# Row maxima of an attention block taken over pairs of key chunks, with four queues written out without loops

### What does this kernel compute?

```python
# x: (4, 256, 128, 128); d = 32; N = 64 * 64 = 4096
out = bilinear_resize(x, 64, 64)
out = relu(bn(conv1x1(out, conv1_w), bn1_s, bn1_b))
q = conv1x1(out, q_w, q_b).reshape(B, d, N)
k = conv1x1(out, k_w, k_b).reshape(B, d, N)
v = conv1x1(out, v_w, v_b).reshape(B, 256, N)
attn = softmax(einsum('bdi,bdj->bij', q, k), axis=-1)
out = gamma * einsum('bcj,bij->bci', v, attn) + out
out = relu(bn(out, bn2_s, bn2_b))
out = bn(conv1x1(out, conv2_w), bn3_s, bn3_b)
return relu(bilinear_resize(out, 128, 128) + x)
```

### What does the change do?

In the seven blocks of a batch that follow the first, the key chunks are taken in pairs. TensorE multiplies the queries with the difference of the pair's keys (odd minus even, split in half precision in `kd`); ScalarE rectifies that product into `above`; TensorE multiplies the queries with the even chunk; one VectorE instruction adds the two and reduces the sum by maximum, which is the maximum over both chunks. The number of matmuls stays 32 a block, the reductions become 16 instructions of two operands, and 16 ScalarE instructions are new. The differences are made once a batch, beside the keys. The shared walk of SyncE, GpSimd, ScalarE and VectorE is written out in full; TensorE keeps its loops.

```diff
 EU = IT * JC
+PU = EU // 2
+JP = JC // 2
+LOWEST = -3.0e38
...
         qm = sb("qm", [3 * D, IB], F16)
+        kd = sb("kd", [3 * D, JP * IB], F16)
+        k_even = sb("k_even", [2 * D, IB])
+        k_diff = sb("k_diff", [2 * D, IB])
+        above = sb("above", [P, 2, IB])
...
-        def walk(eng, enter, block, leave, last_apart=False):
-
-
-
-            def batch(b):
+        def walk(enter, block, leave):
+
+            for b in range(B):
                 enter(b)
-                for n in range(3):
+                for n in range(NB):
                     block(b, n, n)
-                with eng.Fori(0, (NB - 4) // 2) as i:
-                    block(b, i * 2 + 3, 3)
-                    block(b, i * 2 + 4, 4)
-                block(b, NB - 1, NB - 1)
                 leave(b)
-
-            batch(0)
-            if last_apart:
-                with eng.Fori(1, B - 1) as b:
-                    batch(b)
-                batch(B - 1)
-            else:
-                with eng.Fori(1, B) as b:
-                    batch(b)
...
+
+        def maxima_before(b, n):
+
+            return b * (EU + PU * (NB - 1)) + (EU + (n - 1) * PU if not (isinstance(n, int) and n == 0) else 0)
+
+        def pairs_before(b, n):
+
+            return b * (PU * (NB - 1)) + (n - 1) * PU
...
+
+            def difference_above(b, n, u):
+
+                p = u // 2
+                act.wait_ge(above_in, pairs_before(b, n) + (p + 1))
+                if p > 1:
+                    act.wait_ge(emx_free, maxima_before(b, n) + (p - 1))
+                ops.activation(above[:, p % 2, :], (emx, wrk)[MAX_BANK[u]][:, :], ACT.Relu).then_inc(above_rdy, 1)
...
                 ps = acc[bank_of("qk", ck)]
+                if ck % 2 == 0:
+                    at_least(act, qk_done, b * NB + ck)
+                    ops.copy(k_even[:, :], ps[0:2 * D, :])
                 ops.activation(ks[0:2 * D, cs], ps[0:2 * D, :], ACT.Identity, bias=qkb[0:2 * D, :])
                 ops.activation(qs[0:2 * D, cs], ps[2 * D:4 * D, :], ACT.Identity, bias=qkb[2 * D:4 * D, :])
                 ops.activation(qs[2 * D:3 * D, cs], ps[2 * D:3 * D, :], ACT.Identity,
...
+                    if c < NB - 1:
+                        for u in EMAX_AT[t]:
+                            if u % 2 == 0:
+                                difference_above(b, n + 1, u)
                     if t + AHEAD < JT or c < NB - 1:
                         weights_of(s0 + (t + AHEAD), (t + AHEAD) % JT)
...
+            def pair_max(b, n, u):
+
+                p = u // 2
+                dve.wait_ge(emx_rdy, maxima_before(b, n) + (p + 1))
+                dve.wait_ge(above_rdy, pairs_before(b, n) + (p + 1))
+                ops.tensor_tensor_reduce(above[:, p % 2, :], (emx, wrk)[MAX_BANK[u]][:, :], above[:, p % 2, :], 1.0, LOWEST,
+                                         ALU.add, ALU.max, mx[:, p % IT, p // IT:p // IT + 1]).then_inc(emx_free, 1)
+
+            def shift(g, b, n):
+
+                dve.wait_ge(emx_free, maxima_before(b, n) + (PU if n else EU))
+                ops.reduce_max(m4, mx[:, :, 0:JP if n else JC], AX.X).then_inc(m_link, 1)
...
                 ops.tensor_copy(ks[2 * D:3 * D, cs], ks[0:D, cs])
+                if ck % 2:
+                    ops.tensor_tensor(k_diff[:, :], ps[0:2 * D, :], k_even[:, :], ALU.subtract).then_inc(kd_step, 1)
                 for t, r in ((ks, slice(D, 2 * D)), (qs, slice(2 * D, 3 * D))):
                     last = ops.scalar_tensor_tensor(t[r, cs], ps[r, :], qkb[r, :], t[r, cs], ALU.add, ALU.subtract)
                 last.then_inc(qk_done, 1)
+                if ck % 2:
+                    m, ds = ck // 2, slice(ck // 2 * IB, (ck // 2 + 1) * IB)
+                    dve.wait_ge(kd_step, (b * JP + m) * 2 + 1)
+                    ops.tensor_copy(kd[0:2 * D, ds], k_diff[:, :]).then_inc(kd_step, 1)
+                    dve.wait_ge(kd_step, (b * JP + m) * 2 + 2)
+                    ops.tensor_copy(kd[2 * D:3 * D, ds], kd[0:D, ds])
+                    ops.tensor_tensor(kd[D:2 * D, ds], k_diff[D:2 * D, :], kd[D:2 * D, ds], ALU.subtract).then_inc(kd_rdy, 1)
...
+                    units = [u for u in EMAX_AT[t] if u % 2] if more else []
+                    if units and len(EMAX_AT[t]) == 1:
+                        pair_max(b, n + 1, units[0])
...
                     if t + 2 < JT or more:
                         low_parts(s0 + (t + 2), (t + 2) % JT)
-                    if units:
-                        next_max(g + 1, units)
+                    if units and len(EMAX_AT[t]) == 2:
+                        pair_max(b, n + 1, units[0])
...
+
+            def bank_free(b, n, before):
+
+                if before is not None:
+                    p, taken = divmod(before, 2)
+                    if taken:
+                        pe.wait_ge(emx_free, maxima_before(b, n) + (p + 1))
+                    else:
+                        pe.wait_ge(above_rdy, pairs_before(b, n) + (p + 1))
+
+            def pair_unit(b, n, g, u):
+
+                p, taken = divmod(u, 2)
+                m, it = divmod(p, IT)
+                bank = (emx, wrk)[MAX_BANK[u]]
+                if u == 0:
+                    pe.wait_ge(qm_rdy, g + 1)
+                    pe.wait_ge(kd_rdy, b * JP + JP)
+                bank_free(b, n, MAX_BEFORE[u])
+                keys = ks[0:3 * D, 2 * m * IB:(2 * m + 1) * IB] if taken else kd[:, m * IB:(m + 1) * IB]
+                mm(bank[:, :], qm[:, it * P:(it + 1) * P], keys, start=True,
+                   stop=True).then_inc(emx_rdy if taken else above_in, 1)
...
-                            max_unit(g + 1, u, (emx, wrk)[MAX_BANK[u]], MAX_BEFORE[u])
+                            pair_unit(b, n + 1, g + 1, u)
...
 _last = [None, None]
 for _t in range(JT):
     _two = T_WRK[0] <= _t < T_WRK[1]
-    _k = 0 if _t == 0 else 2 if _t in (10, 12, 14, 16, 18, 24, 25) else 1
+    _k = 0 if _t == 0 else 2 if _t in (9, 12, 15, 18, 19, 24, 25) else 1
     _k = min(_k, EU - len(MAX_BANK))
+    assert _k < 2 or len(MAX_BANK) % 2 == 0
     EMAX_AT.append(range(len(MAX_BANK), len(MAX_BANK) + _k))
     for _i in range(_k):
         _b = 1 - MAX_BANK[-1] if _i == 1 or _two else 0
-        MAX_BEFORE.append(0 if _last[_b] is None else _last[_b] + 1)
+        MAX_BEFORE.append(_last[_b])
         _last[_b] = len(MAX_BANK)
         MAX_BANK.append(_b)
 assert len(MAX_BANK) == EU
```

More of the change, by code:

```diff
@@ L121, in attention_block_kernel @@
             sem(n) for n in ("qm_rdy", "emx_rdy", "emx_free", "m_link", "mt_rdy", "m_rdy"))
+        kd_step, kd_rdy, above_in, above_rdy = sem("kd_step"), sem("kd_rdy"), sem("above_in"), sem("above_rdy")
         et_rdy, p_rdy, pl_rdy, pv_done = sem("et_rdy"), sem("p_rdy"), sem("pl_rdy"), sem("pv_done")
@@ L297, in leave @@
                 pass
-            walk(sp, enter, blk, leave, last_apart=True)
+            walk(enter, blk, leave)
             for u in range(LATE, PIECES * NB * B):
@@ L405, in leave @@
                 pass
-            walk(pool, enter, blk, leave, last_apart=True)
+            walk(enter, blk, leave)
             before = LATE
@@ L552, in leave @@
                 pass
-            walk(act, enter, blk, leave, last_apart=True)
+            walk(enter, blk, leave)
             for half in range(2):
@@ L647, in _, with row_max @@
             first_down(1)
-            def row_max(g, u, bank):
-                dve.wait_ge(emx_rdy, g * EU + (u + 1))
+            def row_max(b, u, bank):
+                dve.wait_ge(emx_rdy, maxima_before(b, 0) + (u + 1))
                 ops.reduce_max(mx[:, u % IT, u // IT:u // IT + 1], bank[:, :], AX.X).then_inc(emx_free, 1)
[L653 to L660, removed]
+            def pair_max(b, n, u):
[7 more added lines that the diff above has]
+                ops.reduce_max(m4, mx[:, :, 0:JP if n else JC], AX.X).then_inc(m_link, 1)
                 dve.wait_ge(m_link, g * 4 + 1)
@@ L740, in enter @@
                     elif kind == "max":
-                        row_max(b * NB, i, first_maxima(b, i)[0])
+                        row_max(b, i, first_maxima(b, i)[0])
                         if i == EU - 1:
-                            shift(b * NB)
+                            shift(b * NB, b, 0)
                     elif kind == "bound_row":
@@ L786, in blk @@
                     if more and t == T_SHIFT:
-                        shift(g + 1)
-                    units = list(EMAX_AT[t]) if more else []
-                    if units:
-                        next_max(g + 1, units)
+                        shift(g + 1, b, n + 1)
+                    units = [u for u in EMAX_AT[t] if u % 2] if more else []
+                    if units and len(EMAX_AT[t]) == 1:
+                        pair_max(b, n + 1, units[0])
                     if t == JT - 1:
@@ L811, in leave @@
                     residual(b * NB + (NB - 1), NB - 1, half)
-            walk(dve, enter, blk, leave, last_apart=True)
+            walk(enter, blk, leave)
```

(12 more changed lines are left out.)

### What does the profiler show before the change?

The page is one execution under the profiler, slowest core; times in us unless marked ns, Lnnn a source line. Parts: engine busy times, 40 slices in busy tenths (PEclk is TensorE's granted clock), DMA queues, the critical chain, the costliest instruction groups (busy, mean ns, idle before and its releaser), DMA issues.

```text
span 2547.8 us, 53356 instructions
## 1 busy us (share of the span) xinstructions
PE 2306.3 (91%) x15914; PEld 1633.7 (64%) x15914; DVE 2072.6 (81%) x3339; ACT 1574.1 (62%) x2897; POOL 1578.1 (62%) x1537
## 2 busy tenths in 40 slices
PE   4799999899999999899999999989999999999981
PEld 2377766667566666666747666666656777666660
DVE  7777788887778888788677888878767888888879
ACT  5456666667556666666746666666665666666662
POOL 7870088788338887777823888777860444444475
PEclk8899999999999999999999999999999999999995
DMA  6320022222102222222301222222210111111123
GB/s 206 108 92 1 1 91 99 84 96 103 42 34 92 100 87 95 94 82 98 105 30 48 95 99 99 91 84 99 100 59 17 67 61 64 62 63 66 66 100 132
DMA packets 59188, 204.59 MB, mean 80 GB/s; under 512 B 8736, under 2 KB 9824, under 8 KB 58976
## 3 DMA queue, kind: packets, MB, share of 16 engines
q1 hardware_dynamic: 40544, 135.26, 16.4%
q10 hardware_dynamic: 18432, 67.12, 6.4%
HBM read 135.24 MB, written 67.11 MB: 79 GB/s over the span
## 4 chain that ended last, share of the span: by engine, by line
POOL 34%; issue 27%; PE 24%; DVE 7%; POOLq 4%; ACT 1%; DVEq 0%; ACTq 0%
POOL ct L351 5%; PE acc L1005 5%; PE acc L1007 5%; PE acc L1006 5%; POOL xin L314 4%; POOL rt L339 3%; POOL cd L346 3%; POOL rd L334 3%; POOL dd L322 3%; POOL xin L318 3%; POOL y L344 3%; PE et L883 3%; POOL xin L316 2%; POOL dd L320 2%; PE acc L931 2%
## 5 line engine op out<-in xcount | busy, mean ns | idle before, releaser
L1005 PE MATMUL acc<-vh,ph 128*128 128x257 f16 x4096 | 1122.5, 274 | 31.3 <-DVE pl L675 29.5
L1007 PE MATMUL acc<-vh,pl 128*128 128x257 f16 x4096 | 1118.1, 273 | 0.0
L1006 PE MATMUL acc<-vl,ph 128*128 128x256 f16 x4096 | 1113.0, 272 | 0.0
L424 ACT ACTIVATE ph<-et 128x512 f16<-128x512 f32 x1024 | 608.7, 594 | 577.5 <-PE et L883 560.6
L675 DVE TENSOR_TENSOR pl<-et,ph 128x512 f16<-128x512 f32 x1024 | 697.7, 682 | 106.2 <-ACT et L425 79.8
L425 ACT ACTIVATE et<-et 128x512 f32<-128x512 f32 x1024 | 606.4, 592 | 0.0
L651 DVE TENSOR_REDUCE mx<-emx 128x1 f32<-128x512 f32 x637 | 436.3, 685 | 184.3 <-PE emx L871 175.6
L1006 PEld LDWEIGHTS acc<-vl,ph 128*128 128x128 f16 x4096 | 401.8, 98 | 276.2 <-issue 22.9
L1005 PEld LDWEIGHTS acc<-vh,ph 128*128 128x128 f16 x4096 | 401.0, 98 | 106.4 <-DVE pl L675 38.5
L883 PE MATMUL et<-qs,ks 98*128 (+1 forms) x1024 | 392.0, 383 | 68.1 <-DVE pl L675 66.8
L1007 PEld LDWEIGHTS acc<-vh,pl 128*128 128x128 f16 x4096 | 396.4, 97 | 56.7
(11 more groups left out here) (118 smaller groups left out, 2500.2 us busy)
## 6 DMA issues: line engine op xcount, KB each, us to landing
xres<-in_x SPq DMA_DIRECT2D x146, 512.0 KB, 4.3
out<-xres ACTq DMA_DIRECT2D x128, 512.0 KB, 2.6
xin<-in_x SPq DMA_DIRECT2D x110, 512.0 KB, 3.7
osb<-in_L_conv_conv_w SPq DMA_DIRECT2D x1, 256.0 KB, 7.6
osb<-in_L_conv_v_w SPq DMA_DIRECT2D x1, 256.0 KB, 7.7
hbuf<-in_L_conv_conv_w SPq DMA_DIRECT2D x1, 256.0 KB, 7.5
ident<-identity SPq DMA_DIRECT2D x1, 64.0 KB, 7.7
uw<-up_weights SPq DMA_DIRECT2D x1, 64.0 KB, 2.6
```

The lines of the kernel that those rows point to most:

```text
L424: ops.activation(ph[:, t % 4, :], et[t % 2][:, :], ACT.Exp)
L1005: mm(acc[it][:, 0:C + 1], ph[:, tt % 4, pt], vh[:, tt, 0:C + 1], start=tt == 0, stop=False)
L1006: mm(acc[it][:, 0:C], ph[:, tt % 4, pt], vl[:, tt, :], start=False, stop=False)
L1007: last = mm(acc[it][:, 0:C + 1], pl[:, tt % 4, pt], vh[:, tt, 0:C + 1], start=False, stop=tt == JT - 1)
```

### How long did it take before?

| | before |
|---|---|
| time, median of 3 runs | 2550.02 us |
| time of the profiled execution | 2549.65 us |
| its span in the profile | 2547.8 us |
| mean granted TensorE clock | 0.977 |
| TensorE matmul busy | 2306.3 us, 91% |
| VectorE busy | 2072.6 us, 81% |
| ScalarE busy | 1574.1 us, 62% |
| GpSimd busy | 1578.1 us, 62% |

### Did it help?

New time over old: 0.987, so faster.

The changed kernel took 2516.28 us, the median of four runs (2512.49 to 2519.72), against 2548.95 us for the kernel before in the same comparison: a ratio of 0.987 with a 95% interval of 0.9851 to 0.9888. It is 32.7 us faster; the prediction was 2500 us, with a range of 2462 to 2542 us.

What follows compares the result with a forecast made beforehand. TensorE was taken to bound the blocks, with VectorE close behind, so only TensorE's waits could shrink. The sum was 2550 - 48 - 15 + 13 = 2500 us, with a range of 2462 to 2542 us.

Steps and rivals of the forecast that it cites:

- The loops: Where VectorE's loops turn: without loops the late copies of the queries, for which TensorE waits, go, some 15 us.
- VectorE's relief: In the blocks: with half the maxima gone, about half of TensorE's 96.3 us of waits for `pl` goes, some 48 us.
- What comes back: Key differences add VectorE instructions to each batch's first stage, and rectifications delay some exponentials: some 13 us back.
- The way to a slower time: Fused add and maximum takes over twice a reduction, say 1.6 us, giving 2615 us; chance of slower by over 0.2%: 0.12.

### Why the total was right and its terms were not

**Main cause.** The net gain came from the loops. Writing out the four queues with the maxima left as they were took 29.5 us from the time (2551.57 to 2522.08 us); the pairs beside it changed the time by no more than the runs can resolve, because they gained 36.8 us in the blocks and lost 33.5 us in the stages that make the keys. Pairs with the loops kept, with 16 memsets of 59 ns a block to carry waits, took 23 us longer than the kernel before (2574.93 us). So the two parts do not add up: written-out queues are worth 29.5 us with single maxima and 58.7 us with pairs.

**The loops: forecast 15 us, measured 29.5 us.** I had counted only what TensorE waited for the copies of the queries that VectorE issues late where its loops turn. That is half of a turn. The timeline of the kernel before at one turn, VectorE (start us, length us; idle before and its releaser):

```profile
1074.24 0.69 DVE L675 TENSOR_TENSOR pl<-et,ph 128x512 f16<-128x512 f32 x1
1078.81 0.31 DVE L679 COPY qm<-qs 96x512 f16 x1 [3.88 <-issue]
```

ScalarE:

```profile
1074.02 0.59 ACT L425 ACTIVATE et<-et 128x512 f32<-128x512 f32 x1
1077.77 0.60 ACT L424 ACTIVATE ph<-et 128x512 f16<-128x512 f32 x1 [3.16 <-issue]
```

TensorE, before and after the gap:

```profile
1075.97 0.27 PE L1005 MATMUL acc<-vh,ph 128*128 128x257 f16 x1
1076.08 0.27 PE L1006 MATMUL acc<-vl,ph 128*128 128x256 f16 x1
1076.19 0.27 PE L1007 MATMUL acc<-vh,pl 128*128 128x257 f16 x1
1079.32 0.61 PE L871 MATMUL emx<-ks,qm 96*128 96x512 f16 x1 [2.86 <-DVE qm L679]
1079.72 0.42 PE L1005 MATMUL acc<-vh,ph 128*128 128x257 f16 x1
1079.94 0.42 PE L1006 MATMUL acc<-vl,ph 128*128 128x256 f16 x1
1080.15 0.42 PE L1007 MATMUL acc<-vh,pl 128*128 128x257 f16 x1
```

and the same stretch in windows:

```profile
1077.00:1080.00 3.00, 0.68 (x3) 0.34 (x4) 1.03 (x3) 2.05 (x3) 2.59 (x3) 0.77 0.06 23
1080.00:1083.00 3.00, 3.00 (x15) 2.21 (x14) 1.25 (x2) 1.09 (x2) 3.00 (x3) 0.50 0.16 66
1083.00:1086.00 3.00, 3.00 (x16) 1.92 (x15) 1.76 (x3) 0.50 (x2) 2.62 (x4) 0.60 0.27 109
```

VectorE and ScalarE stand for 3.88 and 3.16 us with nothing to wait for, TensorE runs dry for 2.86 us, and then its matmuls follow each other at 0.21 us instead of 0.11 us: the granted clock is 0.50, the level of 1.2 GHz, and comes back to 2.4 GHz some 6 us later. Of its 0.68 us of work in the first window and its 3.00 us in the second, all at 0.50 (the mean of 0.77 counts the wait in), half is lost by the clock, and 0.40 of the 3.00 us in the third: 0.34 + 1.5 + 1.2 = 3.0 us, as much again as the wait. So this turn costs some 6 us; with all four queues written out and nothing else changed, the four blocks with a turn, one in each batch, went from 72.2, 72.4, 71.5 and 66.8 us to 66.0, 66.0, 66.0 and 64.8 us, 20.1 us together; the last batch's turn cost only 2 us. The window with the turn had stood in front of me with TensorE busy 62.60 us in 70, but it ended just behind the wait, and I didn't follow what the engine did next. The remaining 9.5 us came mostly from looped blocks without a turn, 66.3 to 67.1 us before and 66.0 us written out. Writing out VectorE's queue alone took 16.0 us and left most of those blocks at 67.0 us, so that their cause does not lie in VectorE's queue alone; where it lies was not tried.

The row for instruction loading among the profile's DMA queues bears on the turns: 154 packets in the kernel before, 124 with VectorE's walk written out, 85 with all four, although the written-out program is longer. The Trainium skill says in "Runtime: NRT & Kernel Launch", section "Instruction fetch mechanics", that a taken branch whose target isn't already loaded forces a fetch before execution can go on. The stands of 3.88 and 3.16 us at the turn and the packet counts agree with it; that the stands are such fetches is not shown.

**VectorE's relief: forecast 48 us, measured 36.8 us in the blocks.** I had expected about half of TensorE's 96.3 us of waits for the rest of the weights (`pl`) to go with half of the maxima. Here the mechanism held and the size was 11 us too large. The wait fell from 90.1 us (loops written out, single maxima) to 50.4 us, and the blocks of the middle batches from 66.0 to 64.2 us. I had expected what is left to belong to VectorE's shortcut additions. It now belongs to ScalarE as well: VectorE's `pl` waits 135.8 us for ScalarE's exponentials, where with single maxima it waited 89.0 us; the 16 new rectifications a block, which stand in the same queue, are the likely reason. And the gain needs the written-out queues: with loops the pairs gave 9.0 us in the blocks.

**What comes back: forecast 13 us, measured 33.5 us, all of it in the stages.** This is the step that failed most. The 13 us were to cover the key differences and the exponentials that the rectifications delay. I called the differences "a few VectorE instructions" and did not multiply: four instructions of 0.68, 0.42, 0.28 and 0.68 us on four pairs are 8.2 us a batch, 33 us in the run (39.7 us as measured, since some took longer, most of them in the first batch), in a stage where VectorE is close to full for long stretches. The last batch's whole stage in the kernel before, and in the changed one:

```profile
1879.19:1966.58 87.39, 82.44 (x287) 47.44 (x287) 64.24 (x99) 45.21 (x68) 12.47 (x14) 1.00 0.01 3
1842.72:1942.51 99.79, 89.05 (x287) 49.60 (x287) 72.46 (x115) 47.08 (x72) 12.40 (x14) 0.93 0.00 1
```

In 16 us of this stage the kernel before had VectorE busy 14.22 us and TensorE 15.34 us:

```profile
1903.00:1919.00 16.00, 15.34 (x42) 6.39 (x41) 14.22 (x22) 9.04 (x13) 0.00 (x0) 1.00 0.00 0
```

the changed kernel, in 16 us of its own, 14.93 and 14.23 us, and farther on a window at a mean clock of 0.71:

```profile
1872.00:1888.00 16.00, 14.23 (x38) 6.02 (x39) 14.93 (x23) 7.67 (x11) 0.00 (x0) 1.00 0.00 0
1898.70:1906.70 8.00, 5.60 (x13) 2.01 (x13) 5.27 (x9) 0.31 (x1) 0.00 (x0) 0.71 0.00 0
```

In those 16 us TensorE and VectorE changed places as the busier engine. With the differences made in the first batch only, the later stages went back from 96.1, 97.2 and 99.8 us to 89.5, 92.2 and 87.4 us and the time from 2516.28 to 2495.87 us; with VectorE's four instructions left out of the later batches and ScalarE's copy of the even key chunks kept, the time went to 2500.04 us; with the copy left out and VectorE's instructions kept, it stayed at 2516.34 us (one run). The cost is VectorE's queue in the stage. In the last batch some of it is the clock: the changed kernel's stage of 99.8 us had dips, with TensorE busy 6.6 us longer than before for the same 287 matmuls, and the one without ScalarE's copy had none and took 93.7 us. Whether the copy has to do with the dips is not shown; the kernel with the copy and without VectorE's instructions had none in that stage either.

**The sum.** The forecast of 2500 us missed the 2516.28 us by 16 us because three errors of some 14, 11 and 20 us partly cancelled: too little for the loops, too much for the relief, too little for the differences. The range held by that luck and not because the terms were right. The way to a slower time that I had named, an add and maximum of over twice a reduction's length, did not occur: it took 690 ns against 685 ns.

### What carries over to other kernels?

Price work that is moved out of a loop where it lands: 2.06 us of VectorE per pair of key chunks were small beside 307 us saved, but they fell into a stage where VectorE was already close to full, and took back nearly all that the pairs had gained in the blocks. At a turn of a loop count the stand of every queue and what TensorE's clock does in the microseconds after it; here the second was as dear as the first. When a change has two parts, run each alone: one part made the kernel 29.5 us faster alone, the other 23 us slower, and together they made it 32.7 us faster.

### What did the runs show of the hardware?

- A wait of 2.86 us in a busy stretch was followed by some 6 us at the 1.2 GHz level: matmuls of 257 columns took 420 ns and followed each other at 0.21 us, instead of 270 ns and 0.11 us. The Trainium skill, in "TensorE: Matmul & The Clock Gate", Part 1, has TensorE's clock gated between these two levels by how busy the engine has been. A window of 3 us at 0.50 behind the wait agrees, and so do the means of 0.77 and 0.60 before and after it, in which the level changes.
- The custom VectorE instruction that adds, reduces by maximum and writes its sum out took 690 ns on 128x512 from a bank and a buffer, as the plain reduction (685 ns) and the plain subtraction (682 ns) did; reading its maximum out is an instruction of its own, of 83 ns.
- Blocks in loops were slower than written-out ones even where nothing turned: 67.1 against 66.0 us with single maxima, 66.7 against 64.2 us with pairs. With single maxima, writing out VectorE's queue alone mended one block in each middle batch (66.9 to 65.9 us) and left the others at 67.0 us. Why is open.
